# Moving the first five FFN norms one item earlier, and two reorderings at the seam between the two stages

## The edit

The five norms' pieces move one item earlier (tile 4's scale and rounding move from tile 1's body into the last items, its quantising from tile 2's body into item 18, and tile 5's statistics from tile 3's body into item 18). Tile 4's maximum gets a third column of `xamax`. Tile 0's integer scale, which GpSimd made after `out_s`, is made by VectorE directly behind the second maximum of tile 0. In tile 2's body the gate product of quarter 0 is issued ahead of the first mix.

```diff
+        def xamax_at(t, b):
+            return 2 if isinstance(t, int) and t == 4 else b
...
             def y_int_scale(t):
...
                 nc.gpsimd.tensor_scalar(out_s[:, t:t + 1], yamax[:, b:b + 1], down_c[:, :], 1.0, ALU.mult, ALU.mult)
+                if t == 0:
+                    return
                 pool.wait_ge(yrec_set, t + 1)
...
-            def gate_up(t, b, n):
+            def gate_up(t, b, n, between=None):
...
                 last.then_inc(gate_done, 1)
+                if between is not None:
+                    between()
...
-                    if had_:
+                    first_mix = isinstance(t, int) and t == 2 and n == 0
+                    if had_ and not first_mix:
                         mix_transposes(t - 2, b, n)
...
-                        gate_up(t, b, n)
+                        gate_up(t, b, n, (lambda: mix_transposes(0, 0, 0)) if first_mix else None)
...
# ScalarE
+                if k == NI - 4:
+                    act_e.wait_ge(xq_set, 1)
                     ln_normalise(2, 0)
                 if k == NI - 2:
                     first_silu(2)
-                    ln_normalise(3, 1)
+                    ln_round(3, 1)
+                    act_e.wait_ge(xq_set, 3)
+                    ln_normalise(4, 0)
...
                     first_silu(3)
-                    ln_round(3, 1)
-                    act_e.wait_ge(xq_set, 3)
-                    ln_normalise(4, 0)
+                    ln_round(4, 0)
...
# VectorE
+                if k == 12:
+                    ln_scale_first(0, 0)
                 if k == 13:
-                    ln_scale_first(0, 0)
-                if k == NI - 4:
                     ln_scale_first(1, 1)
+                    ln_quantise(0, 0)
...
                 if k == 14:
-                    ln_quantise(0, 0)
+                    ln_quantise(1, 1)
+                if k == NI - 3:
+                    ln_quantise(2, 0)
                 if k == NI - 2:
-                    ln_quantise(2, 0)
-                    ln_scale_first(3, 1)
+                    ln_quantise(3, 1)
+                    ln_scale_first(4, 0)
+                if k == NI - 1:
+                    ln_stats(5, 1, st)
+                    ln_aggregate(5, 1, st)
                 a_lower(k)
                 if k == NI - 1:
...
-                    ln_quantise(3, 1)
+                    ln_quantise(4, 0)
...
-                if k == NI - 4:
+                if k == 14:
                     ln_stats(2, 0, st)
                     ln_aggregate(2, 0, st)
-                if k == NI - 3:
+                if k == NI - 4:
+                    ln_scale_first(2, 0)
                     ln_stats(3, 1, st)
                     ln_aggregate(3, 1, st)
-                    ln_scale_first(2, 0)
+                if k == NI - 3:
+                    ln_scale_first(3, 1)
...
-                    if isinstance(t, int) and t == 2 and n == 1:
-                        ln_quantise(4, 0)
                     if rnd and n == 0 and gu:
                         y_step = y_max(t - 3, o, 1, (2, 4), s)
+                    if isinstance(t, int) and t == 3 and n == 0:
+                        y_clip(0, 0, s, y_max_all(0, s, y_step))
+                        y_reciprocal(0, 0)
+                        dve.wait_ge(yrec_set, 1)
+                        ts(yqs[:, 0:1], yrec[:, 0:1], up_s[:, 0:1], QB, ALU.mult, ALU.mult).then_inc(yqs_set, 1)
...
             multiply(1, 1, 1)
-            ln_scale_first(4, 0)
             level = st.did(butterfly(0, 2, 1))
```

More of the change, by code:

```diff
@@ L114, in gated_moe_bitnet_kernel @@
         xmax = sb("xmax", [P, 2], F32)
-        xamax = sb("xamax", [P, 2], F32)
+        xamax = sb("xamax", [P, 3], F32)
         xrec = sb("xrec", [P, 2], F32)
@@ L287, in turn_x @@
                 sp.wait_ge(xq_set, t + 1)
-                if t >= 1:
+                if t == 2:
+                    sp.wait_ge(xqT_set, 32)
+                elif t >= 1:
                     sp.wait_ge(gate_done, NQ * (t - 1) + 1)
@@ L402, in ffn_factors @@
                 b = t % 2
+                a = xamax_at(t, b)
                 pool.wait_ge(xamax_set, t + 1)
@@ L405, in ffn_factors @@
                     pool.wait_ge(sg_set, NQ * (t - 1))
-                nc.gpsimd.tensor_scalar(gate_s[:, b:b + 1], xamax[:, b:b + 1], gate_c[:, :], 1.0, ALU.mult, ALU.mult)
-                nc.gpsimd.tensor_scalar(up_s[:, t:t + 1], xamax[:, b:b + 1], up_c[:, :], 1.0, ALU.mult,
+                nc.gpsimd.tensor_scalar(gate_s[:, b:b + 1], xamax[:, a:a + 1], gate_c[:, :], 1.0, ALU.mult, ALU.mult)
+                nc.gpsimd.tensor_scalar(up_s[:, t:t + 1], xamax[:, a:a + 1], up_c[:, :], 1.0, ALU.mult,
                                         ALU.mult).then_inc(factors_set, 1)
@@ L436, in _ @@
                 if k == NI - 3:
+                    n = ffn_scale(2, n)
                     pool.wait_ge(factor_c_set, 1)
                     ffn_factors(0)
+                    ffn_factors(1)
                 if k == NI - 2:
-                    ffn_factors(1)
-                    n = ffn_scale(2, n)
-            n = ffn_scale(3, n)
+                    n = ffn_scale(3, n)
             pool.wait_ge(xn2_set, 3)
@@ L880, in _ @@
                     weight_round(w - 1, 3)
-                if k == 13:
+                if k == 12:
                     ln_round(0, 0)
                     ln_normalise(1, 1)
+                if k == 13:
+                    ln_round(1, 1)
                 if k == NI - 4:
-                    ln_round(1, 1)
+                    ln_round(2, 0)
                 if k == NI - 3:
                     first_silu(1)
-                    ln_round(2, 0)
+                    act_e.wait_ge(xq_set, 2)
+                    ln_normalise(3, 1)
                 if k == NI - 2:
                     first_silu(3)
-                    ln_round(3, 1)
-                    act_e.wait_ge(xq_set, 3)
-                    ln_normalise(4, 0)
+                    ln_round(4, 0)
             def y_round(t, b, m):
@@ L942, in body @@
                         y_widen(t_rnd, b_rnd, m)
[L943 to L946, removed]
+                    if xt and n == 0:
                         ln_normalise(t + 1, 1 - b)
@@ L1008, in _ @@
             for t in range(1, 4):
-                body(t, t % 2, had_=t >= 2, rnd=t >= 3, rnd_last=False, xt=t >= 3)
+                body(t, t % 2, had_=t >= 2, rnd=t >= 3, rnd_last=False, xt=False)
             with act_e.Fori(2, NT // 2 - 1) as pair:
@@ L1218, in ln_max, with ln_clip @@
                                                      apply_absolute_value=True))
-            def ln_clip(b, s, max_step):
+            def ln_clip(t, b, s, max_step):
+                a = xamax_at(t, b)
                 s.wait(max_step)
-                ts(xamax[:, b:b + 1], xmax[:, b:b + 1], Q_EPS, None, ALU.max).then_inc(xamax_set, 1)
+                ts(xamax[:, a:a + 1], xmax[:, b:b + 1], Q_EPS, None, ALU.max).then_inc(xamax_set, 1)
             def ln_reciprocal(t, b):
+                a = xamax_at(t, b)
                 dve.wait_ge(xamax_set, t + 1)
-                nc.vector.reciprocal(xrec[:, b:b + 1], xamax[:, b:b + 1]).then_inc(xrec_set, 1)
+                nc.vector.reciprocal(xrec[:, b:b + 1], xamax[:, a:a + 1]).then_inc(xrec_set, 1)
             def ln_quantise(t, b):
@@ L1254, in ln_scale_first @@
                 step = ln_max(t, b, st)
-                if t == 4:
-                    dve.wait_ge(factors_set, 3)
-                ln_clip(b, st, step)
+                if 2 <= t < 4:
+                    dve.wait_ge(factors_set, t - 1)
+                ln_clip(t, b, st, step)
                 ln_reciprocal(t, b)
@@ L1326, in _ @@
                     weight_clip(2, 2)
-                    ln_quantise(1, 1)
                     multiply(0, 0, 0)
@@ L1427, in body @@
                         y_step = y_max(t - 3, o, 1, (2, 4), s)
-                    if rnd and n == 1:
+                    later = rnd and not (isinstance(t, int) and t == 3)
+                    if later and n == 1:
                         y_reciprocal(t - 3, o)
@@ L1436, in body @@
                             bfly_step = s.did(butterfly(o, n, 1))
-                    if rnd and n == 0:
+                    if later and n == 0:
                         y_step = y_max_all(o, s, y_step)
@@ L1447, in body @@
                     if ln and n == 1:
-                        ln_clip(o, s, max_step)
+                        ln_clip(t + 1, o, s, max_step)
                     if ln2 and n == 3:
                         ln_aggregate(t + 2, b, s)
-                    if rnd and n == 0:
+                    if later and n == 0:
                         y_clip(t - 3, o, s, y_step)
@@ L1523, in flags @@
                 return dict(gu=t < NT, bf=1 <= t <= NT, ym=2 <= t < NT, rnd=3 <= t, fin=4 <= t,
-                            ln=4 <= t < NT - 1, ln2=3 <= t < NT - 2)
+                            ln=4 <= t < NT - 1, ln2=4 <= t < NT - 2)
             multiply(1, 1, 0)
@@ L1543, in _ @@
```

(2 more changed lines are left out.)

## The computation

```python
def act_quant(x):                      # per token
    scale = 128 / clip(max(abs(x)), 1e-5)
    return clip(round(x * scale), -128, 127) / scale
def weight_quant(w):                   # -1, 0 or 1, times mean(abs(w))
    ...
x = x + tanh(g_xattn) * where_expert(silu(n1 @ C[e].T) * (n1 @ C[e].T)) @ C[e].T   # n1 = layernorm(x)
h = act_quant(layernorm(x))
gate, up = h @ weight_quant(w_gate).T, h @ weight_quant(w_up).T
y = act_quant(fwht(silu(gate) * up)) @ weight_quant(w_down).T
x = x + tanh(g_ffn) * y
```

## The kernel as it stood

| | |
|---|---|
| median of 3 runs | 410.17 us (409.91 to 410.43) |
| the profiled execution | 410.21 us, span 408.5 us |
| busy share of the span | PE 95%, DVE 89%, ACT 72%, POOL 44% |
| share of the chain that ended last | PE 78%, DVE 7%, DMA 6%, issue 3%, ACT 3% |
| mean granted TensorE clock | 0.998 |

### Profiler output for the unedited kernel

The page is one execution under the profiler, slowest core; times in us unless marked ns, Lnnn a source line. Parts: engine busy times, 40 slices in busy tenths (PEclk is TensorE's granted clock), DMA queues, the critical chain, the costliest instruction groups (busy, mean ns, idle before and its releaser), DMA issues.

```text
span 408.5 us, 7207 instructions
## 1 busy us (share of the span) xinstructions
PE 387.0 (95%) x2214; PEld 271.4 (66%) x2214; DVE 363.9 (89%) x641; ACT 292.9 (72%) x450; POOL 178.0 (44%) x211
## 2 busy tenths in 40 slices
PE   3899999999999998989999999999999999999893
PEld 2458788888877764756666666666666666667752
DVE  5887668788799989999999999999999999998981
ACT  7366688687884524577887887887887888877970
POOL 1757501014033302054657667566576575532013
PEclk9999999999999999999999999999999999999999
DMA  6759674083000004224645435336246256355242
GB/s 234 221 177 408 225 241 172 1 307 105 0 15 13 2 13 65 43 48 80 84 84 116 95 72 117 82 72 129 66 88 128 50 104 129 41 114 112 46 92 77
DMA packets 48840, 43.58 MB, mean 107 GB/s; under 512 B 42673, under 2 KB 42673, under 8 KB 46769
## 3 DMA queue, kind: packets, MB, share of 16 engines
q1 hardware_dynamic: 44080, 27.04, 24.6%
q0 software_dynamic: 4736, 16.26, 17.6%
HBM read 21.26 MB, written 4.19 MB: 62 GB/s over the span
## 4 chain that ended last, share of the span: by engine, by line
PE 78%; DVE 7%; DMA 6%; issue 3%; ACT 3%; POOL 1%; POOLq 0%; DVEq 0%; ACTq 0%; SPq 0%
PE bank L510 20%; PE bank L644 13%; PE bank L651 11%; PE bank L627 11%; PE bank L620 11%; PE bank L472 9%; DMA stage<-wgate_dram 3%; DMA yqT<-yq 2%; DVE ct_lo L1042 1%; PE bank L521 1%; DMA xs<-x_dram,order 1%; PE bank L575 1%; PE bank L582 1%; ACT y L899 1%; ACT y L916 1%
## 5 line engine op out<-in xcount | busy, mean ns | idle before, releaser
L644 PEld LDWEIGHTS bank<-cst,mT 128*128 128x128 f32 x512 | 66.6, 191 | 12.7 <-ACT y L916 2.3
L644 PE MATMUL bank<-cst,mT 128*128 128x128 f32 x512 | 67.6, 275 | 3.3 <-ACT mT L911 3.3
L651 PE MATMUL bank<-wq,yqT 128*128 128x512 bf16 x240 | 61.1, 379 | 1.3 <-DMA yqT<-yq 1.3
L620 PE MATMUL bank<-wq,xqT 128*128 128x512 bf16 x240 | 61.6, 379 | 0.0
L627 PE MATMUL bank<-wq,xqT 128*128 128x512 bf16 x240 | 61.6, 379 | 0.0
L911 ACT ACTIVATE mT<-bank 128x512 f32<-128x512 f32 x64 | 37.6, 592 | 17.1 <-PE bank L472 17.1
L899 ACT ACTIVATE y<-y,yqs 128x512 int8<-128x512 f32 x56 | 40.2, 718 | 12.3 <-POOL yqs L397 12.3
L413 POOL DMA_INDIRECT out_dram<-res,order x15 | 18.4, 1224 | 68.4 <-DVE res L1402 64.7
L936 ACT ACTIVATE sg<-bank,gate_s 128x512 f32<-128x512 f32 x60 | 41.0, 683 | 7.3 <-PE bank L620 7.2
L916 ACT ACTIVATE y<-bank 128x512 f32<-128x512 f32 x64 | 37.6, 589 | 11.1 <-PE bank L644 11.0
L1266 DVE TENSOR_TENSOR prod<-bank,sg 128x512 f32<-128x512 f32 x64 | 43.5, 680 | 0.6 <-ACT sg L936 0.5
(11 more groups left out here) (168 smaller groups left out, 809.5 us busy)
## 6 DMA issues: line engine op xcount, KB each, us to landing
mixed<-mixed POOLq DMA_DIRECT2D x15, 512.0 KB, 5.7
stage<-ctx_dram SPq DMA_DIRECT2D x4, 1024.0 KB, 6.8
stage<-wgate_dram SPq DMA_DIRECT2D x4, 1024.0 KB, 9.2
stage<-wup_dram SPq DMA_DIRECT2D x4, 1024.0 KB, 4.6
stage<-wdown_dram SPq DMA_DIRECT2D x4, 1024.0 KB, 4.7
yqT<-yq SPq DMA_TRANSPOSE x60, 2.4
cst<-consts_dram SPq DMA_DIRECT2D x1, 274.0 KB, 3.0
xs<-x_dram,order POOLq DMA_INDIRECT x16, 4.0
```

The source lines that it names most:

```text
L620: last = nc.tensor.matmul(ps_gate[:, :], xqT[:, b, c, :], wq[:, 0, c * F + 512 * n:c * F + 512 * (n + 1)], start=(c == 0), stop=(c == DC - 1))
L644: last = nc.tensor.matmul(bank_[:, c * P:(c + 1) * P], mT[:, n % 2, c, :], had, start=True, stop=True)
L651: last = nc.tensor.matmul(ps_down[b][:, :], yqT[:, m, g, :], wq[:, 2, block_ * D:(block_ + 1) * D], start=(m == 0 and g == 0), stop=(m == ...
```

## Timing with the edit

Change in run time: -0.37%.

The changed kernel took 408.9 us (median of 8 runs, 407.85 to 409.55) against 410.29 us (409.91 to 410.93): a ratio of 0.9963, interval 0.9951 to 0.9974, or 1.4 us less. The profiled execution took 409.26 us with a span of 407.5 us, at a mean granted clock of 0.997.

The account below looks back on a forecast made before the run. TensorE was taken to set the pace; closing its gaps of 1.57 and 1.81 us returns together 3.4 us, less 0.3 to 0.7 us taken off, giving 407.3 us, range 406.3 to 409.2.

Parts of the forecast that it names:

- both gaps: TensorE's idle times before tile 2's first mix and a Hadamard product of tile 3; together 3.4 us expected back.
- The gap of 1.57 us ahead of the first mix: TensorE's wait in tile 2 for VectorE's last combination of tile 0; all 1.57 us expected back.
- The gap of 1.81 us ahead of tile 3's third Hadamard product: TensorE's wait for ScalarE, itself waiting for GpSimd's integer scale; the 1.81 us expected back.
- This should just fit: Norms moved up load VectorE around 110 to 125 us, where it was busy 13.01 of 15 us; expected to fit.
- must land sooner: The DMA half sum of tile 0 has less time; one of three reasons for taking off 0.3 to 0.7 us together.
- VectorE was to deliver tile 2's combination about when TensorE, now earlier, wants it: VectorE has less room in tiles 2 and 3, with TensorE 3.4 us earlier; part of the 0.3 to 0.7 us taken off.
- The way to slower: Earlier norms make VectorE late for item products; some five items lose about 1 us each, giving 411.8 us; slower 0.06.

## Afterwards

### Why the prediction was half right

The forecast was 407.3 us, 2.9 us faster; the kernel took 408.9 us, 1.4 us faster, near the slow end of the range of 406.3 to 409.2 us. The main cause of the outcome: both gaps closed as forecast, worth 3.65 us in the trace, and 2.39 us of it were paid again at three new waits of TensorE, for which the forecast had taken off 0.3 to 0.7 us. What stays, 1.17 us in the trace, hangs for the most part on the integer scale of tile 0. With only that put back on GpSimd, TensorE took 33.05 us from tile 0's third mix to tile 2's fourth, where the scale can act; with the whole change it took 31.91, before the change 32.99. That kernel took 410.0 us, and one beside it on the same chip that keeps the scale and has the changed kernel's trace (only a weight sum is issued one product later) 408.74 us, with six and four executions.

- **Which gaps, and how large: right, but the first is worth less on balance.** The gap of 1.57 us ahead of the first mix was to vanish, and 1.61 us came between the last item's transposes and the second mix. But it closed from both sides: counted from the transposes at 75 us, VectorE's last combination of tile 0 ended only 0.61 us sooner (82.34 against 82.95 us), where the forecast had about 1.2, and TensorE came out of the items 0.72 us later, the loss of the next point. So the second mix came 0.89 us sooner. The gap of 1.81 us ahead of tile 3's third Hadamard product was to vanish with the scale made at once, and 2.04 us came: ScalarE, which had waited 2.50 us for GpSimd, did not wait.
- **"This should just fit", of the norms moved up among the items: wrong, 0.72 us.** The prediction looked at VectorE's busy time. The loss began on ScalarE: the rounding of tile 0 and the normalising of tile 1 came to stand ahead of item 13's silu and held it up by 0.95 us, so that TensorE waited at the sum of the third weight. With the silu first again and that sum issued one product later, items 8 to 18 took 71.23 us instead of 71.62, against 70.90 before; the sum later by itself changed nothing in the trace, since the next wait stood behind it. The other 0.33 us seem to be VectorE, with tile 0's quantising and a wait for tile 1's norm ahead of the low half of item 13's activations; that was not tried.
- **The half sum of tile 0, which a DMA adds, "must land sooner": named, but sized too small.** It cost 0.80 us at the third mix in the changed kernel's trace, and 0.06 to 0.95 us in four others with the same order there. Its DMA was issued at 157.72 us, TensorE would have been at the third mix at 163.34 us (0.80 us before it was), which left 5.6 us, and the DMA took 6.4; in the kernel before it had 5.9 us and took 5.7. So in this execution half of the 1.61 us gained at the first mix was lost at the third. With the mix ahead of the gate again TensorE waited 0.33 us at the first and not at the third, which came 0.51 us earlier; the time, 0.9952 of the kernel before, was no worse. So the gate product ahead of the mix shows no worth here: it filled a gap that was not the last one. The Trainium skill (Trainium Kernel Development and Optimization, "Key Constraints") says that DMAs of the SP, ACT and POOL queues run on the same 16 engines and interleave. The traces agree as far as they go: with the DMA transpose of tile 3's input, which that gate product releases, issued 0.5 us behind the half sum's DMA, the half sum took 5.6 to 6.5 us, with 1.3 us between them 5.3 to 5.7. The transpose was not moved by itself.
- **VectorE was to deliver tile 2's combination about when TensorE, now earlier, wants it: right in kind, mis-sized.** It was 0.70 us late and cost 0.87 us; 0.5 us had been put down for the scale in one piece on VectorE, which held the butterflies for 0.83 us (172.39 to 173.22). With its steps spread among VectorE's large operations the wait was 0.29 us; the time, 0.9943 of the kernel before (0.9923 to 0.9962), is not told from the whole change's 0.9963 (0.9951 to 0.9974).
- **By the trace the two halves of the change do not add.** The scale alone, put into the kernel before, gained 0.55 us, and the change without the scale 0.27 us, against 1.17 us together; the times (0.9989, 0.9972 and 0.9963 of the kernel before) are too coarse to show it. Of the 1.18 us that the scale alone gained up to tile 2's mix half was lost in tile 4's body, where ScalarE waited 1.60 us for tile 5's shift. In the changed kernel, where tile 5's statistics are made in item 18, ScalarE waits 1.12 us there and TensorE not at all; the statistics were not moved by themselves.
- **The way to slower**, about 1 us at each of some five items, did not come: among the items there was one place, with 0.72 us.

Open: how much norms and gate product bring. Up to the third mix it is 0.09 us in the changed kernel's trace, and 0.33 and 0.82 us in two others with the same program up to there; the timed kernel without the scale gives 1.1 us (0.4 to 1.8). How soon the half sum lands moves single executions by up to 0.7 us, which is about the size of the disagreement.

### What to carry to other kernels

After closing a gap, look at what the engine meets next: the gain of a gap ends at the next arrival that was on time only because of the gap, here a DMA that had 5.6 us and took 6.4, and VectorE's combination of tile 2, which had been ready 2 us early and came 0.70 us late. When small work is moved up in the program, look on each engine at what it now stands in front of: 1.3 us of ScalarE work ahead of a silu held a whole item up. Chains of tiny dependent steps belong behind large operations, not between two of them in one piece: spreading one took 0.41 us off TensorE's wait in the trace.

### What was not expected of the hardware

GpSimd's operation on a 128x1 column took 0.25 us or 2.3 us, by what VectorE did beside it. The same out_s of tile 0 in the kernel before, beside VectorE's butterflies and with the reciprocal that the scale needs, then in the changed kernel:

```profile
175.38 2.27 POOL L395 TENSOR_SCALAR out_s<-yamax,down_c 128x1 f32<-128x1 f32 x1 [4.38 <-DVE yamax L1392]
176.31 0.16 DVE L1396 RECIPROCAL yrec<-yamax 128x1 f32<-128x1 f32 x1
```

```profile
172.97 0.25 POOL L400 TENSOR_SCALAR out_s<-yamax,down_c 128x1 f32<-128x1 f32 x1 [2.75 <-DVE yamax L1414]
173.21 1.30 POOL L414 TENSOR_SCALAR gate_s<-xamax,gate_c 128x1 f32<-128x1 f32 x1
```

In the changed kernel VectorE was at its own 128x1 steps at 172.97 us, and out_s took 0.25 us; at 173.22 us the butterflies began, and the next column took 1.30 us. So on GpSimd the scale was late because an operation ahead of it was long, not because of its own 0.26 us; but that is only a part of the 2.50 us that ScalarE waited. In the kernel before ScalarE was free from 175.41 us, the reciprocal was ready 1.06 us later, at 176.47, since VectorE's small steps stood among its butterflies there, and GpSimd began the scale 1.15 us after that, at 177.62; the last 0.29 us are the scale itself and its way to ScalarE. The Trainium skill (SBUF — State Buffer, "Who interferes with whom") states that a VectorE instruction with two inputs in SBUF contends with a GpSimd instruction that reads SBUF, and that the one that comes second is held until the other ends; the butterflies have two such inputs, and these rows agree, though 2.27 us is as long as two butterflies in a row (1.2 us each) and not one. GpSimd's spans in a profile are rough, but ScalarE's wait of 2.50 us ended with them.

The DMA of the half sum, 512 KB from the same lines of the program, took from 5.6 to 6.5 us to land in the five traces that have tile 2's gate product ahead of the first mix. The time to the transposes at 75 us varied by 1.1 us between executions (74.63 to 75.74); comparisons of less than a microsecond between single traces have to be made from a row behind that.
